# Edge MLP's last results given back in parts of 16 and 12 columns, and layer two's weights zeroed and loaded inside its own block

## What was changed

The last destination set is given back in two parts. Its first four units get a sum, a tanh, a turn back, an addition, a layernorm and 16 indirect writes of their own, and the other three the same with 12 writes. `narrow` makes a view of the normalisation for some of the columns; the last set's columns now stand in the order of the units. The phase that zeroed and loaded layer two's weights is gone: the zeroing and eight loads now stand ahead of the first relation in layer two's block, and 32 loads behind its gathers, each with a wait on the engines that use them.

```diff
@@ edge_mlp_phase
-    varied_at = {("m", 0): (-1, 0), ("post", 2 * NC - 1): (len(units), 0)}
+    LAST_SET, FIRST_HALF = 2 * NC - 1, G * QUAD
+    varied_at = {("m", 0): (-1, 0), ("post", LAST_SET): (len(units) - 1, 1), ("post", LAST_SET + 1): (len(units), 0)}
+    HALF_AT = order["z", NC - 1, QUAD + 1]
...
-        def piece(kind, q):
+        def piece(kind, c, q):
-            return q if kind == "m" else slot(q)
+            return q if kind == "m" or c == NC - 1 else slot(q)
...
             def keep(kind, c):
-                sp.wait_ge(post.normed, 2 * c + KINDS[kind] + 1)
+                last = kind == "z" and c == NC - 1
+                sp.wait_ge(post.normed, 2 * c + KINDS[kind] + (2 if last else 1))
...
-            def put(c):
-                pool.wait_ge(post.normed, 2 * c + 2)
+            def put(c, first=0, end=CHUNK, more=0):
+                pool.wait_ge(post.normed, 2 * c + 2 + more)
...
-                for k in range(CHUNK):
+                for k in range(first, end):
...
-            put(NC - 1)
+            put(NC - 1, 0, FIRST_HALF)
+            put(NC - 1, FIRST_HALF, CHUNK, 1)
...
+                halves = r == LAST_SET
-                if b == 0:
-                    wait(pe, res_ok, r)
+                if b == 0 or halves:
+                    wait(pe, res_ok, r + b)
...
+                if n - 2 == Q * LAST_SET + QUAD - 1:
+                    finish(LAST_SET)
-            made_results(2 * NC - 1, 1)
-            finish(2 * NC - 1)
+            made_results(LAST_SET, 1)
+            finish(LAST_SET + 1)
... ScalarE
+                if u - 1 == Q * LAST_SET + QUAD - 1:
+                    tanh(LAST_SET, 2 * LAST_SET + 1)
...
-            tanh(2 * NC - 1)
-            post.squares(act, 2 * NC - 1, post_rows("z", NC - 1))
-            post.roots(act, 2 * NC - 1)
+                if u - 1 == HALF_AT:
+                    post.narrow(0, FIRST_HALF).squares(act, LAST_SET, post_rows("z", NC - 1)[:, 0:FIRST_HALF, :])
+            post.roots(act, LAST_SET)
+            tanh(LAST_SET + 1, 2 * LAST_SET + 2)
+            post.narrow(FIRST_HALF, CHUNK).squares(act, LAST_SET + 1, post_rows("z", NC - 1)[:, FIRST_HALF:, :])
+            post.narrow(FIRST_HALF, CHUNK).roots(act, LAST_SET + 1)
... VectorE
+            def give_half(n, a, b):
+                dve.wait_ge(back, LAST_SET + n + 1)
...
+                nc.vector.tensor_tensor(to[:, a:b, 0:F].rearrange("p (s g) f -> p s g f", g=G), x, came, ALU.add).then_inc(released["z"], 1)
...
+                post.narrow(a, b).centre(dve, to[:, a:b, 0:F], to[:, a:b, F + 1:2 * F + 1])
+            def finish_half(n, a, b):
+                here = result(NC - 1)[:, a:b, F + 1:2 * F + 1]
+                post.narrow(a, b).finish(dve, LAST_SET + n, here, here)
...
+                if u == HALF_AT:
+                    give_half(0, 0, FIRST_HALF)
+                if u - 1 == HALF_AT:
+                    post.narrow(0, FIRST_HALF).vary(dve, LAST_SET)
-            give_back("z", NC - 1)
-            post.vary(dve, 2 * NC - 1)
-            post_finish("z", NC - 1)
+            finish_half(0, 0, FIRST_HALF)
+            give_half(1, FIRST_HALF, CHUNK)
+            post.narrow(FIRST_HALF, CHUNK).vary(dve, LAST_SET + 1)
+            finish_half(1, FIRST_HALF, CHUNK)
@@ graph_kernel, layer two
-            pad_phase(nc, "pad2", [wpad[:], w["root1"][:], w["root2"][:], w["rel"][:]], [... 40 loads ...])
             with Phase(nc, "layer2") as st:
...
+                wide = pad_part(st, block, nc, "pad2", [wpad[:], w["root1"][:], w["root2"][:], w["rel"][:]],
+                                [... the 8 loads of wpad ...])
+                @block.tensor
+                def _(pe):
+                    pe.wait_ge(*wide)
                 scans2, after = message_part(st, block, nc, s, "msg2", ...)
+                narrow = pad_part(st, block, nc, "pad3", [], [... the other 32 loads ...])
...
+                @block.tensor
+                def _(pe):
+                    pe.wait_ge(*narrow)
+                @block.scalar
+                def _(act):
+                    act.wait_ge(*narrow)
                 scans3 = second_relation_part(st, block, nc, s, "msg3", ...)
```

More of the change, by code:

```diff
@@ L1530, in _ @@
     def _(sp):
-        sp.wait_ge(zeroed, len(tiles))
+        wait(sp, zeroed, len(tiles))
         for place, source in places:
@@ L1712, in __init__, with narrow @@
         self.chain = None
+    def narrow(self, a, b):
+        one = RowNorm.__new__(RowNorm)
+        one.nc, one.rows, one.n, one.eps, one.turn, one.chain = self.nc, self.rows, b - a, self.eps, self.turn, self.chain
+        one.square = self.square[:, a * F:b * F]
+        one.mean, one.var, one.inv, one.root, one.newton = (t[:, a:b] for t in (self.mean, self.var, self.inv, self.root, self.newton))
+        one.own, one.centred, one.squared, one.rooted, one.normed, one.varied = (
+            self.own, self.centred, self.squared, self.rooted, self.normed, self.varied)
+        return one
     def spread(self, ap):
@@ L1909, in keep @@
                 else:
-                    sp.wait_ge(released["z"], 2 * (c + 1))
+                    sp.wait_ge(released["z"], 2 * (c + 1) + (1 if last else 0))
                     sp.dma_start(here(slots_h), result(c)[:, :, F + 1:2 * F + 1]).then_inc(kept[c % 2], 16)
@@ L1970, in transpose @@
                 for g in range(G):
-                    last = nc.tensor.transpose(rows_ps[:, u % 2, g * P:(g + 1) * P], stacked(kind, c)[:, G * piece(kind, q) + g, :],
+                    last = nc.tensor.transpose(rows_ps[:, u % 2, g * P:(g + 1) * P], stacked(kind, c)[:, G * piece(kind, c, q) + g, :],
                                                s["ident16"][:])
@@ L1984, in middle @@
             def middle(kind, c, q):
-                u, n = order[kind, c, q], piece(kind, q)
+                u, n = order[kind, c, q], piece(kind, c, q)
                 pe.wait_ge(hid_ok, u + 1)
@@ L2014, in made_results @@
                         last = nc.tensor.matmul(res_ps[32 * j:32 * j + 32, :], w["post_w2"][:, h, slot(q), :],
-                                                mid[:, (Q * r + q) % MIDS, h, :], start=(b == 0 and h == 0),
-                                                stop=(h == 1 and q + QUAD >= Q), tile_position=(0, 32 * j))
+                                                mid[:, (Q * r + q) % MIDS, h, :], start=((b == 0 or halves) and h == 0),
+                                                stop=(h == 1 and (q + QUAD >= Q or halves)), tile_position=(0, 32 * j))
                 last.then_inc(added, 1)
@@ L2058, in evacuate, with tanh @@
                 last.then_inc(hid_ok, 1)
-            def tanh(r):
-                act.wait_ge(added, 2 * (r + 1))
+            def tanh(r, count):
+                act.wait_ge(added, count)
                 wait(act, back, r)
@@ L2077, in _ @@
                 if u >= 1 and (u - 1) % Q == Q - 1:
-                    tanh((u - 1) // Q)
+                    tanh((u - 1) // Q, 2 * ((u - 1) // Q + 1))
+                if u - 1 == Q * LAST_SET + QUAD - 1:
+                    tanh(LAST_SET, 2 * LAST_SET + 1)
                 for kind, c in centre_at.get(u - 1, []):
@@ L2165, in give_back @@
                     post.centre(dve, to[:, :, 0:F], to[:, :, F + 1:2 * F + 1])
+            def give_half(n, a, b):
+                c, pieces = NC - 1, slice(a // G, b // G)
+                dve.wait_ge(back, LAST_SET + n + 1)
+                came = back_ps[:].rearrange("p (g s f) -> p s g f", g=G, f=F)[:, slice(0, 2 * QUAD, 2) if n == 0 else slice(1, 2 * (Q - QUAD), 2)]
+                x = row("z", c)[:, a:b, 0:F].rearrange("p (s g) f -> p s g f", g=G)
+                to = result(c)
+                if n == 0:
+                    ring.done(dve, PUT + c % 2, ROUND * (c // 2))
+                    dve.wait_ge(kept[c % 2], 32 * (c // 2))
+                    nc.vector.tensor_copy(to[:, :, F], row("z", c)[:, :, F]).then_inc(released["z"], 1)
+                nc.vector.tensor_tensor(to[:, a:b, 0:F].rearrange("p (s g) f -> p s g f", g=G), x, came, ALU.add).then_inc(released["z"], 1)
+                if n == 0:
+                    nc.vector.tensor_scalar(to[:, :, 2 * F + 1], w["number"][:], float(c * E), None, ALU.add).then_inc(back_ok, 1)
+                dve.wait_ge(released["z"], 2 * (c + 1) + n)
+                post.narrow(a, b).centre(dve, to[:, a:b, 0:F], to[:, a:b, F + 1:2 * F + 1])
+            def finish_half(n, a, b):
+                here = result(NC - 1)[:, a:b, F + 1:2 * F + 1]
+                post.narrow(a, b).finish(dve, LAST_SET + n, here, here)
             def post_finish(kind, c):
@@ L2937, in graph_kernel @@
             column = lambda v: v.rearrange("(p a) -> p a", a=1)
[L2938 to L2947, removed]
             with Phase(nc, "layer2") as st:
@@ L2963, in _ @@
                     nc.vector.memset(eps[:], EPS).then_inc(eps_set, 1)
```

(14 more changed lines are left out.)

## What the kernel has to compute

```python
h = jnp.maximum(_layernorm(x, axis=-1), 0.0)
x = x + _L0_gnn_ref(h, edge_index, edge_attr_2, L0_gnn_weight)
h = jnp.maximum(_layernorm(x, axis=-1), 0.0)
x = x + _L1_gnn_ref(h, edge_index, ...)      # below
h = jnp.maximum(_layernorm(x, axis=-1), 0.0)
x = x + _L2_gnn_ref(h, edge_index, edge_type_8, ...)
h = jnp.maximum(_layernorm(x, axis=-1), 0.0)
x = x + _L3_gnn_ref(h, edge_weight, src, dst)

# _L1_gnn_ref (the Edge MLP)
h = jax.nn.relu(x @ pre_w1 + pre_b1) @ pre_w2 + pre_b2
msg = jax.nn.relu(h[src] @ conv_w + conv_b)
agg = jax.ops.segment_sum(msg, dst, num_segments=h.shape[0])
h = jnp.concatenate([h, agg], axis=-1)
out = jnp.tanh(jax.nn.relu(h @ post_w1 + post_b1) @ post_w2 + post_b2)

# _rgcn_layer, twice in _L2_gnn_ref, with a relu between
out = x @ root + bias
for r in range(8):
    agg = s / jnp.clip(cnt, 1.0)[:, None]    # mean over edges of type r
    out = out + agg @ W[r]
```

## Baseline

| | us |
|---|---|
| median of 3 runs | 8205.17 (8202.06 to 8205.66) |
| profiled execution | 8206.5 |
| its span | 8204.8 |
| TensorE (PE) busy | 4342.4 (53%) |
| VectorE (DVE) busy | 3674.9 (45%) |
| ScalarE (ACT) busy | 1846.4 (23%) |
| GpSimd (POOL) busy | 5887.4 (72%) |

### One profiled run, no edit

How to read it: one execution, slowest core, us unless ns; L and a number is a source line. 1 busy time by engine, 2 the same in 40 slices (tenths; PEclk the granted TensorE clock), 3 DMA queues, 4 the chain that set the end, 5 groups by cost and what they waited for, 6 DMA issues and landing times. The chain is left out here.

```text
span 8204.8 us, 56302 instructions
## 1 busy us (share of the span) xinstructions
PE 4342.4 (53%) x15180; PEld 2090.6 (25%) x15263; DVE 3674.9 (45%) x8115; ACT 1846.4 (23%) x3355; POOL 5887.4 (72%) x5905
## 2 busy tenths in 40 slices
PE   4644415620069999999466564004767767534000
PEld 1101104410024444444234453002323323211000
DVE  8967637740036655555388443102434334333000
ACT  5856520000022223232000111002323323111000
POOL 3776777777577777774577676777777777777775
PEclk9765558755589999999687776557888888755555
DMA  7000011000212212221111231001111111222002
GB/s 203 14 4 23 16 29 19 7 6 7 58 31 22 18 21 23 23 22 16 17 14 32 54 36 20 13 14 13 21 21 12 14 11 14 21 36 39 6 7 67
DMA packets 389843, 212.89 MB, mean 26 GB/s; under 512 B 274273, under 2 KB 372357, under 8 KB 385009
## 3 DMA queue, kind: packets, MB, share of 16 engines
q0 software_dynamic: 189216, 56.84, 8.9%
q1 hardware_dynamic: 198760, 144.99, 7.2%
q10 hardware_dynamic: 1548, 7.40, 0.2%
HBM read 107.22 MB, written 101.53 MB: 25 GB/s over the span
## 5 line engine op out<-in xcount | busy, mean ns | idle before, releaser
L2744 POOL DMA_INDIRECT prop_rows<-step,places x1176 | 1149.1, 977 | 365.7 <-issue 357.4
L2440 PE MATMUL steps_mid_ps<-late_hid,w_self 128*128 128x500 f32 x1600 | 838.0, 674 | 249.3 <-DVE late_mid L2553 247.6
L1996 PE MATMUL emlp_mid_ps<-emlp_hid,w_self 128*128 128x512 f32 x1568 | 727.8, 596 | 13.4 <-DVE emlp_msgs L2120 13.4
L1934 POOL DMA_INDIRECT t_h<-msgs,tile_write x392 | 402.8, 1028 | 236.7 <-issue 120.4
L763 POOL DMA_INDIRECT sorted_once<-low_a_data,low_a_place x392 | 392.9, 1002 | 226.4 <-issue 118.9
L1945 POOL DMA_INDIRECT msgs<-t_x,tile_src x392 | 416.4, 1062 | 174.8 <-issue 119.1
L2120 DVE TENSOR_SCALAR emlp_mid<-emlp_mid_ps,w_self_b 128x512 f32<-128x512 f32 x392 | 292.5, 746 | 545.1 <-PE emlp_mid_ps L2000 440.4
L1945 POOL DMA_INDIRECT msgs<-t_x,tile_dst x392 | 429.8, 1096 | 119.4 <-issue 119.4
L2440 PEld LDWEIGHTS steps_mid_ps<-late_hid,w_self 128*128 128x128 f32 x1600 | 347.6, 222 | 658.1 <-issue 605.0
L763 POOL DMA_INDIRECT sorted_src<-high_a_data,high_a_place x392 | 396.2, 1011 | 141.1 <-issue 118.6
L2365 POOL DMA_INDIRECT t_y<-kept,b_write_i x392 | 393.4, 1004 | 145.1 <-issue 119.1
(11 more groups left out here) (461 smaller groups left out, 10114.3 us busy)
## 6 DMA issues: line engine op xcount, KB each, us to landing
prop_rows<-step,places POOLq DMA_INDIRECT x1176
emlp_same<-same_flat SPq DMA_DIRECT2D x14, 896.0 KB, 4.3
t_y<-zero SPq DMA_DIRECT2D x8, 1487.5 KB
close_done_rows<-t_y SPq DMA_DIRECT2D x25, 476.0 KB
step<-msgs SPq DMA_DIRECT2D x18, 448.0 KB, 2.7
sorted_once<-low_a_data,low_a_place POOLq DMA_INDIRECT x392
sorted_src<-high_a_data,high_a_place POOLq DMA_INDIRECT x392
msg_rows<-t_h,a_gather POOLq DMA_INDIRECT x392
```

Source lines behind the costliest of these rows:

```text
L1934: pool.indirect_dma_start(out=out, out_offset=bass.IndirectOffsetOnAxis(ap=tiles[2][:, c * CHUNK + k:c * CHUNK + k + 1], axis=0), in_=resu ...
L1996: last = nc.tensor.matmul(mid_ps[:, i % 2, :], w[what][:, j, h * P:(h + 1) * P], hid[:, u % 2, j, :], start=(j == 0), stop=(kind == "m" an ...
L2440: last = nc.tensor.matmul(banks["mid"][:, h, 0:M], w["self"][:, j, h * P:(h + 1) * P], self.hid[:, u % 2, j, :], start=(j == 0), stop=(j = ...
L2744: pool.indirect_dma_start(out=rows[:, g, k * width:(k + 1) * width], out_offset=None, in_=table, in_offset=bass.IndirectOffsetOnAxis(ap=ga ...
```

## Timing with the edit

The edit hardly moved the run time (-0.36%).

The kernel takes 8173.1 us after the change (8169.49 to 8178.25), against 8204.52 us before it in the runs beside it (8198.32 to 8205.66): 31.4 us less, a ratio of 0.9964 with a 95% interval of 0.9953 to 0.9975. The profiled execution has a span of 8174.9 us.

What follows compares the result with a forecast made beforehand. The prediction took GpSimd to set the time where the change acts: 6.5 us from the last set in two parts plus 23.5 us from the weights inside the block make 30 us, 8205.2 - 30 = 8175 us, between 8164 and 8188.

Steps and rivals of the forecast that it cites:

- The gathers' start reaches the end: Layer two's 392 gathers on GpSimd: they run without a break, so what their start gains should reach the end.
- The last set in two parts: End of the Edge MLP: first write at about 3948.3 us instead of 3954.49, 6 to 7 us gained, 6.5 in the sum.
- the 6.17 us of the forecast: First write after the last unit's eviction: expected at 3944.15 + 3.28 + 0.89 us, about 3948.3, against 3954.49 before.
- the 32.20 us in which GpSimd has nothing to do: End of the Edge MLP: GpSimd's idle time, placed behind the last unit, until the last set's result is normalised.
- The weights inside the block: Start of layer two: gathers start beside zeroing and loading, so of 24.1 us about 23.5 us are gained.
- entering the block: Start of layer two's block: all that is left ahead of the gathers, some 0.6 us.
- TensorE's weights about when it needs them: Layer two's first group: it takes eight gathers, so TensorE needs its weights about when they are there.
- the break of 2.21 us behind the first write: GpSimd's writes of the last set: the break probably stays, elsewhere, and hints that small loads hold up indirect transfers.
- The prediction's other side: Small loads beside GpSimd's indirect transfers: if each of 40 costs the break, 88 us lost, 8263 us; chance for slower 0.03.

## Review

### Why the prediction was right, and where its steps were off

The prediction was 8175 us, from 6.5 us for giving the last set back in two parts and 23.5 us for moving the weights into layer two's block, with everything behind shifted by the sum. The measured time is 8173.1 us.

**The main cause: GpSimd's first gather no longer waits for the weights.** Before the change the profile's page shows layer two's gathers as an unbroken row: 119.1 of their 145.3 us of idle time are the 0.30 us of issue between two of them, and the rest is one gap of 26.23 us ahead of the first. In that gap VectorE zeroed four tiles, SP issued 40 loads and every engine waited for the last to land, while the gathers need none of the weights. After the change the gap is 2.31 us and the first gather comes 3.27 us behind the last write, not 27.20 us. That this is the cause was tried both ways. With this part of the change alone the kernel took 8178.4 us, 24.1 us less than before. With all 40 loads in layer two's block and GpSimd waiting for them it took 8194.3 us, and without that one wait 8170.2 us: 24.1 us for the wait, and next to nothing for the boundary of the block that went.

The Trainium skill's page "DMA: Bandwidth & Descriptors", section "Rules for kernel authors", says to issue a transfer early, compute, and wait for its semaphore late. The runs agree: the wait for all 40 loads costs 24.1 us where GpSimd makes it and nothing measurable where only the engines that use the weights make it.

**The gathers' start reaches the end.** The prediction took it that what the gathers' start gains is not given back. That held: from the first gather to the end of the span there were 4186.8 us before and 4185.2 us after, with a mean granted clock of TensorE of 0.70 and 0.69 in that stretch, so the gain doesn't come from later stages or another clock. With all 40 loads ahead of the gathers TensorE's first product came 13.9 us later and the time didn't grow (8170.2 us against 8173.1), as GpSimd's gathers run on into buffers for seven groups of eight and TensorE catches up: GpSimd's next transfer behind the gathers, which waits for their results, started 527.9 us behind the first gather, against 528.5 us. What counts in this stage is when the gathers start.

**The last set in two parts: right, with two errors that cancel in part.** The prediction let the first write start 4.17 us behind the last unit's eviction (VectorE's copy of its sums out of PSUM), 3.28 us for variance, root and last product, as they took for all 28 columns, and 0.89 us to the write. It took 2.95 us. The tiles are smaller, and the root no longer waits for ScalarE's table. Before the change that load, which follows a tanh, stood in the way for 0.65 us, from the end of the variance at 3950.94 us:

```profile
3950.30 1.28 ACT L1737 ACT_TABLE_LOAD   x1
3951.59 0.32 ACT L1737 ACTIVATE emlp_post_root<-emlp_post_var,emlp_eps 128x28 f32<-128x28 f32 x1
```

After it the table had been loaded for an earlier root, at 3934.04 us, and the root follows the variance's end at 3947.47 us by 0.04 us. On the other side the eviction itself comes 0.44 us later, counted from the sum of the first four units (16.67 us, 16.23 before). Between the last two units TensorE now turns the first part's results back; that was not in the sum:

```profile
3938.89 0.60 PE L2038 MATMUL emlp_back_ps<-ident,emlp_res 128*128 128x128 f32 x4
```

So the first write gained the 6.17 us of the forecast (3954.49 - 3948.32), 1.22 us more and 0.44 us less, 6.95 us in all, where 6 to 7 were expected. With this part alone the kernel took 8195.3 us, 7.2 us less than before, which the interval of its runs doesn't tell from no gain; the stretch from the first sum to the first write shrank by 6.96 us there. One reading was wrong without weight in the sum: of the 32.20 us in which GpSimd has nothing to do, which the prediction put behind the last unit, 21.9 us lie ahead of the end of that unit's eviction (3922.29 to 3944.15) and 10.3 us behind it.

**The weights inside the block: right to half a microsecond.** Expected were 24.1 us of zeroing, loading and waiting less some 0.6 us for entering the block, 23.5 us; the gap shrank by 23.93 us. Entering the block was counted twice: the zeroing starts 3.13 us behind the last write, where it started 3.11 us behind it before, and the first gather follows the zeroing's start by 0.14 us. The prediction expected TensorE's weights about when it needs them: all its first waits are on rows, none on weights. The eight loads are issued by 3996.07 us (3992.40 + 3.67), and the first product with them starts at 4002.89.

**A reading that didn't hold: the break of 2.21 us behind the first write.** The prediction's other side rested on it: small loads beside GpSimd's indirect transfers might hold them up, 88 us for 40 loads; and the break was expected to stay, but elsewhere. Before the change the break stood beside a direct store that SP issued for 2.61 us. After it the break is still 2.21 us, still behind the first write, and it is over before that store is issued; the writes beside the store keep their usual 0.30 us. And 40 loads beside the gathers hold none of them up: 494.6 us from first to last. So the store doesn't make the break, and the small loads make none. It stands behind the last chunk's first write in all six kernels that ran. A long wait alone doesn't bring it: before the change GpSimd waited 9.24 and 74.86 us for the results of the two chunks ahead of the last, and there the second write came after the usual 0.30 us, while the first one took 1.74 us and not 0.97. What makes the break stays open.

### What to carry to other kernels

Ahead of a stage that one engine paces, ask for each thing in the gap whether that engine needs it; what only others need can be loaded beside its first work, with the wait on the engine that reads it. Inside a stage that is paced in this way a consumer could start 14 us late here and lose nothing, so where such loads stand matters little, but one wait on the pacing engine cost all of them, 24.1 us. And where an engine idles for the last piece of a batch, giving it the earlier pieces first gains the time from the last piece's end to the batch's, here 7 us, as long as the rest is ready before the first part is through.

### What the runs showed of the hardware

SP issues small loads one behind the other: before the change 12 took 5.62 us, 16 took 7.39 and 12 took 5.79, some 0.47 us each, pieces of 0.1 KB about as long as pieces of 16 KB, and they landed 1.6 to 1.8 us after their issue, in the median. Forty pieces are 5.62 + 7.39 + 5.79 = 18.8 us for whoever waits for the last.

A block's end and start cost GpSimd next to nothing beside the wait for its own last write. Between the last write of one block and the first gather of the next GpSimd is idle for 2.31 us. Where it waits inside one block for its indirect writes to land before it issues the next transfer, it is idle for 2.34 us behind the first graph layer's writes and 2.19 us behind the last layer's, both before the change. Indirect writes of one column landed there 2.1 us after the start of their issue, in the median. The Trainium skill's page "DMA: Bandwidth & Descriptors", section "Anatomy of one DMA — SWDGE (gpsimd) path", gives about 2.0 us of fixed cost for a transfer issued by GpSimd, most of it until the target memory has confirmed the write; the 2.1 us agree with it.

The pace of a whole execution varies a little: in the profiled execution with the weights alone moved, which has a span of 8196.0 us where the median of that kernel is 8178.4, the gathers of layer two run from 4002.0 to 4498.0 us, 496.0 us, and in the one with all loads ahead, 8167.4 us long, 494.6. The rest is spread over other stages: the last set's first sum, up to which the two kernels do the same work, starts at 3935.0 us in the one and at 3924.3 in the other. A difference of 7 us in 8200 is therefore read from gaps between rows sooner than from spans.
